# Causal attention: full banks of exponentials per step, and the causal mask of one-head diagonal units moved into VectorE's row maximum

## What was changed

Three things are changed. The narrow key blocks of a step are laid side by side, so that a step has nine blocks of four pieces of 512 columns (ten in the first step of a layer) in place of twelve of 128 to 512; each block has one quarter of the buffer of exponentials in turn. A query-major unit that holds one head (384 or 512 keys wide) is no longer masked by a matmul: VectorE adds a mask from SBUF and takes the maximum in one instruction, whose elementwise result nobody reads. Units of two and four heads keep the matmul. The rest of the diff carries the counts of blocks and pieces through the waits; GpSimd's small tasks are hung behind masked blocks in place of key tiles.

```diff
+def by_matmul(u):
+    _, _, _, share, _, diagonal = SU[u]
+    return diagonal and share > 1
...
+LATER_BLOCKS = [((0, 0),), ((0, 1),), ((1, 0), (3, 0)), ((4, 1),), ((2, 0), (6, 1)), ((1, 1),), ((5, 1), (7, 1)), ((2, 1),), ((3, 1),)]
+RING_OF_BLOCKS = 4
...
+def spans(s, q):
+    found, at = [], 0
+    for kt, part in blocks(s)[q]:
+        lo, hi = max(CH * part, P * kt), CH * (part + 1)
+        found.append((kt, part, lo, hi, at))
+        at += hi - lo
+    return found
...
+        def exponentials(S, q):
+            own, at = divmod((block_base(S) + q) % RING_OF_BLOCKS, 2)
+            return pt[:, own, :, CH * at:CH * at + CH]
...
             def query_major(l, s, u):
...
-                                     start=True, stop=not diagonal)
-                    if diagonal:
+                                     start=True, stop=not by_matmul(u))
+                    if by_matmul(u):
                         last = pe.matmul(out_b[:, c0 + width - P:c0 + width], identb, mask_q, start=False, stop=True)
...
             def key_major(l, s, q, j):
...
+                for kt, part, lo, hi, at in spans(s, q):
+                    diagonal = lo == P * kt and not masks_after(l, s)
+                    last = pe.matmul(out_b[:, at:at + hi - lo], key_stack(l, s)(j)[0:rows, P * kt:P * kt + P],
+                                     query_columns(s, slice(0, rows), j, lo, hi), start=True, stop=not diagonal)
...
             def attention(l):
...
-                        if last_quad(S, q) is not None:
-                            act.wait_ge(pv_done, last_quad(S, q) + 1)
+                        wait(act, pv_done, block_base(S) + q - RING_OF_BLOCKS + 1)
+                        act.activation(exponentials(S, q)[:, j, 0:width_of(s, q)], bank[KM_BANKS[i % len(KM_BANKS)]][:, 0:width_of(s, q)], ACT.Exp,
                                        scale=1 / np.sqrt(D)).then_inc(p_ready, 1)
...
             def maximum(l, s, u):
...
+                if diagonal and not by_matmul(u):
+                    wait(dve, su_used, added_before(S, u))
+                    dve.tensor_tensor_reduce(unread[ADDED.index(u) % 2][:, 0:width], src, later_keys[:, CH - width:CH], 1.0, LEAST, ALU.add, ALU.max, to).then_inc(su_used, 1)
+                else:
+                    dve.tensor_reduce(to, src.rearrange("p (j k) -> p j k", j=share), AX.X, ALU.max).then_inc(su_used, 1)
```

More of the change, by code:

```diff
@@ L63 @@
 NEG = -1e30
+LEAST = -3e38
 ROWS = 96
@@ L89 @@
 SU = score_units()
+def by_matmul(u):
+    _, _, _, share, _, diagonal = SU[u]
+    return diagonal and share > 1
 NSU = len(SU) + 1
 FIRST_HALF = sum(qt < HALF for qt, *_ in SU)
[L94 to L103, removed]
-def last_of(s, part):
-    return max(n for n, (_, a) in enumerate(quads(s)) if a == part)
@@ L111, in queries @@
[L111 to L133, removed]
+FIRST_BLOCKS = [((0, 0),), ((1, 0), (3, 0)), ((2, 0),),
+                ((0, 1),), ((1, 1),), ((4, 1),), ((2, 1),), ((5, 1), (7, 1)), ((6, 1),), ((3, 1),)]
@@ new lines, with blocks @@
+LATER_BLOCKS = [((0, 0),), ((0, 1),), ((1, 0), (3, 0)), ((4, 1),), ((2, 0), (6, 1)), ((1, 1),), ((5, 1), (7, 1)), ((2, 1),), ((3, 1),)]
+HALF_BLOCKS = 3
+HALF_PIECES = 4 * HALF_BLOCKS
+FIRST_PIECES = 4 * len(FIRST_BLOCKS)
+RING_OF_BLOCKS = 4
+def blocks(s):
+    return LATER_BLOCKS if s else FIRST_BLOCKS
+def spans(s, q):
[5 more added lines that the diff above has]
+    return found
@@ new lines, in width_of, with diagonals, masked_blocks, block_base @@
+def width_of(s, q):
+    return sum(hi - lo for _, _, lo, hi, _ in spans(s, q))
+def diagonals(s, q):
+    return [at for kt, _, lo, _, at in spans(s, q) if lo == P * kt]
+def masked_blocks(s):
+    return [q for q in range(len(blocks(s))) if diagonals(s, q)]
+def last_of(s, part):
+    return max((q, i) for q, block in enumerate(blocks(s)) for i, (_, a) in enumerate(block) if a == part)
+def block_base(S):
+    return len(LATER_BLOCKS) * S + (len(FIRST_BLOCKS) - len(LATER_BLOCKS)) * len(range(0, S, STEPS))
@@ L136, in unit_base, with piece_base, place_of_block, added_before @@
+def piece_base(S):
+    return 4 * block_base(S)
+def place_of_block(i):
+    return next((s, i - block_base(s)) for s in reversed(range(STEPS)) if i >= block_base(s))
 def unit_base(S):
     return NSU * S - len(range(0, S, STEPS))
+ADDED = [u for u in range(len(SU)) if SU[u][5] and not by_matmul(u)]
+def added_before(S, u):
+    at = ADDED.index(u) - 2
+    if at >= 0:
+        return unit_base(S) + ADDED[at] + 1
+    return unit_base(S - 1) + ADDED[at] + 1 if S else 0
 def units_behind_pieces(l, lead):
-    work = np.array([[queries(s, n // 4)[1] - queries(s, n // 4)[0] + P for n in range(PIECES)] for s in range(STEPS)], float)
@@ L146, in units_behind_pieces @@
-    at = (np.arange(STEPS)[:, None] + np.cumsum(work, 1) / work.sum(1)[:, None]).flatten()
+    work = [np.array([width_of(s, n // 4) + P for n in range(4 * len(blocks(s)))], float) for s in range(STEPS)]
+    at = np.concatenate([s + np.cumsum(w) / w.sum() for s, w in enumerate(work)])
     cost = np.array([share * width + P for _, _, _, share, width, _ in SU] + [4 * CH], float)
@@ L163, in units_behind_pieces @@
         for u, t in enumerate(s - 1 - lead + through):
-            while at[n] < t - 1e-9 or u > 1 and n < PIECES - 1:
+            while at[n] < t - 1e-9 or u > 1 and n < FIRST_PIECES - 1:
                 n += 1
@@ L170 @@
 BEFORE_PIECES = (20, 31)
-SECOND_AT = (HALF_PIECES - 1, 9)
+SECOND_AT = (HALF_PIECES - 1, 7)
 SECOND_BY = 0.98
@@ L281, in program @@
         mhalf = sb("mhalf", [P, TC], F32)
-        cst = sb("cst", [P, 5, P], F32)
-        before_it, all_ones = cst[:, 3, :], cst[:, 4, :]
-        ident = cst[:, 0, :]
+        cst = sb("cst", [P, 8, P], F32)
+        later_keys = cst[:, 0:4, :].rearrange("p a m -> p (a m)")
+        ident, before_it, all_ones = cst[:, 4, :], cst[:, 6, :], cst[:, 7, :]
         cstb = sb("cstb", [P, 3, P], BF16)
-        identb, mask_q, mask_k = cstb[:, 0, :], cstb[:, 1, :], cstb[:, 2, :]
+        mask_q, identb, mask_k = cstb[:, 0, :], cstb[:, 1, :], cstb[:, 2, :]
         bias_a = sb("bias_a", [P, 3], F32)
@@ L343, in program @@
                      for m, (n, shape) in enumerate((("idf", [P, TT, 2]), ("ssum", [P, 4, TT]))))
+        unread = [nc.alloc_sbuf_tensor_at(f"unread{n}", [P, CH], F32, offset=base[1] + (28 + 2 * n) * kb) for n in range(2)]
         few = nc.alloc_sbuf_tensor_at("few", [P, 6, NEXP], F32, offset=at + 6144)
@@ L655, in attention @@
                     if s == STEPS - 1:
-                        sp.wait_ge(st_ready, PIECES * S)
+                        sp.wait_ge(st_ready, piece_base(S))
                         load_unit(l, 1)
@@ L671, in attention @@
                 spread_inverses(S, 1)
-                sp.wait_ge(st_ready, PIECES * STEPS * (l + 1))
+                sp.wait_ge(st_ready, piece_base(STEPS * (l + 1)))
                 load_unit(l, 2)
@@ L752, in mask_exponentials @@
                 S = step_no(l, s)
[L753 to L759, removed]
-                            pool.affine_select(block, block, [[0, 4], [1, P]], ALU.is_ge, 0.0, base=0, channel_multiplier=-1).then_inc(masked, 1)
[L761 to L770, removed]
@@ L772, in last_step @@
-            def last_step(l, kt):
-                if kt == 0:
+                for i, q in enumerate(masked_blocks(s)):
+                    if masks_after(l, s):
+                        own = exponentials(S, q)
+                        pool.wait_ge(p_ready, piece_base(S) + 4 * q + 4)
+                        for at in diagonals(s, q):
+                            block = own[:, :, at:at + P]
+                            pool.affine_select(block, block, [[0, 4], [1, P]], ALU.is_ge, 0.0, base=0, channel_multiplier=-1).then_inc(masked, 1)
+                    if s == 0 and q == HALF_BLOCKS - 1:
+                        zero_inverses(l)
+                        if l == 0:
+                            split_weights(1, rt_h[:, :, :], rt_l[:, :, :], P)
+                    if S == 1:
+                        count = len(masked_blocks(s))
+                        add_bias(TT * i // count, TT * (i + 1) // count)
+                    if s == STEPS - 1:
+                        last_step(l, i)
+                    elif s and i in DIVIDE_BEHIND:
+                        divide(l, s - 1, DIVIDE_BEHIND.index(i))
@@ L775, in last_step @@
+            def last_step(l, i):
+                if i == 0:
                     split_unit(l, 0)
-                if kt == 1:
+                if i == 1:
                     divide(l, STEPS - 2, 0)
-                if kt == 2:
+                if i == 2:
+                    divide(l, STEPS - 2, 1)
+                if i == 3:
                     split_unit(l, 1)
[L780 to L784, removed]
+                if i == 4:
+                    rstds(2 * l + 1, 0, 2)
@@ L825, in split_expert @@
                 if e == 0:
-                    pool.wait_ge(pv_done, NQ * STEPS * (f + 1))
```

(77 more changed lines are left out.)

## What the kernel has to compute

```python
x = x + attn_a(layernorm(x))      # one key/value head for 16 query heads
x = x + ffn(layernorm(x))
x = x + attn_b(layernorm(x))      # 16 key heads, ALiBi bias, the gate mask of its own
x = x + ffn(layernorm(x))

scores = einsum('bnhd,bmd->bhnm', q, k) / sqrt(16)
scores = where(triu(ones(n, n), 1), -inf, scores)      # causal
attn = softmax(scores)                                  # row maximum, exponentials, division by the sum
out = einsum('bhnm,bmd->bnhd', attn, v)
```

## The kernel as it stood

| | |
|---|---|
| median of 3 runs | 1051.63 us |
| span of the profiled execution | 1051.1 us |
| TensorE matmul busy | 997.1 us (95%), 6818 instructions |
| VectorE busy | 759.5 us (72%), 1564 instructions |
| ScalarE busy | 589.0 us (56%), 1262 instructions |
| GpSimd busy | 410.8 us (39%), 434 instructions |
| mean granted clock of TensorE | 0.987 |

### One profiled run, no edit

One profiled execution on the slowest core, in us unless ns is written; L12 is line 12 of the kernel. 1 busy time (PEld: TensorE's weight loads), 2 busy tenths in 40 slices (PEclk: granted clock), 3 DMA queues, 4 the chain that ended last, 5 costly groups with the idle time before them and its releaser, 6 DMA issues.

```text
span 1051.1 us, 19787 instructions
## 1 busy us (share of the span) xinstructions
PE 997.1 (95%) x6818; PEld 638.7 (61%) x6818; DVE 759.5 (72%) x1564; ACT 589.0 (56%) x1262; POOL 410.8 (39%) x434
## 2 busy tenths in 40 slices
PE   4899999999999999999999999999999999999998
PEld 3533333433348889988886434343343588899887
DVE  6788888888547686447878888888883558764575
ACT  4525776777764335653344657677777643456432
POOL 3420544322443507725743102323234362274470
PEclk9869999999999999999999999999999999999999
DMA  4721212110114415644249533234401152256351
GB/s 133 193 41 30 47 42 43 39 43 13 28 28 149 142 46 155 188 116 118 79 112 227 107 51 57 50 72 74 76 12 44 42 201 60 73 179 165 119 180 51
DMA packets 66755, 95.23 MB, mean 91 GB/s; under 512 B 19669, under 2 KB 50821, under 8 KB 64599
## 3 DMA queue, kind: packets, MB, share of 16 engines
q1 hardware_dynamic: 46645, 52.54, 18.5%
q10 hardware_dynamic: 13100, 22.53, 8.8%
q0 software_dynamic: 6912, 18.88, 7.0%
HBM read 66.59 MB, written 26.67 MB: 89 GB/s over the span
## 4 chain that ended last, share of the span: by engine, by line
PE 74%; DVE 13%; ACT 4%; DMA 3%; issue 3%; POOL 2%; SPq 1%; ACTq 0%; DVEq 0%; POOLq 0%
PE o_ps L1055 14%; PE st_ps L1037 11%; PE su_ps L996 7%; PE st_ps L245 7%; PE st_ps L246 7%; PE st_ps L247 6%; DVE mab L1677 4%; PE st_ps L996 3%; PE o_ps L1195 3%; PE su_ps L1195 3%; PE su_ps L1101 2%; ACT pt L1403 2%; PE st_ps L1230 2%; PE su_ps L1000 2%; DVE xn L1561 1%
## 5 line engine op out<-in xcount | busy, mean ns | idle before, releaser
L1403 ACT ACTIVATE pt<-st_ps 128x512 f32<-128x512 f32 (+3 forms) x768 | 329.0, 495 | 174.4 <-PE st_ps L1037 117.4
L1037 PE MATMUL st_ps<-qs,ks 99*128 99x512 bf16 (+9 forms) x768 | 245.0, 332 | 9.6 <-ACT pt L1403 7.0
L760 POOL TENSOR_SCALAR_AFFINE_SELECT pt<-pt 128x512 f32<-128x512 f32 x120 | 76.2, 635 | 351.5 <-ACT pt L1403 351.5
L1677 DVE TENSOR_REDUCE mab<-su_ps 128x1 f32<-128x512 f32 (+3 forms) x302 | 190.0, 659 | 23.4 <-PE su_ps L1000 16.2
L996 PE MATMUL su_ps<-ks,qs 102*128 102x512 bf16 (+7 forms) x538 | 162.3, 331 | 4.7 <-DVE mc L1677 2.7
L1055 PE MATMUL o_ps<-pt,vp 128*32 128x512 f32 (+3 forms) x1536 | 163.7, 501 | 1.9 <-POOL pt L760 1.0
L1037 PEld LDWEIGHTS st_ps<-qs,ks 99*128 99x128 bf16 (+2 forms) x768 | 73.7, 98 | 116.0 <-ACT pt L1403 65.0
L841 POOL DMA_INDIRECT rows_in<-rows,source x80 | 79.0, 987 | 97.5 <-DVE source L1937 73.7
L1677 DVE TENSOR_REDUCE mab<-st_ps 128x1 f32<-128x512 f32 (+2 forms) x152 | 100.2, 660 | 13.7 <-PE st_ps L1000 10.6
L1429 ACT CAST hh<-hf 128x512 fp32r<-128x512 f32 x64 | 39.7, 621 | 124.4 <-DVE hf L1892 124.4
L996 PEld LDWEIGHTS su_ps<-ks,qs 96*128 96x128 bf16 (+1 forms) x538 | 52.8, 99 | 84.0 <-DVE mab L1677 48.5
(11 more groups left out here) (230 smaller groups left out, 2031.4 us busy)
## 6 DMA issues: line engine op xcount, KB each, us to landing
wu_raw<-w_units_dram SPq DMA_DIRECT2D x32, 384.0 KB, 3.2
outs<-rows_out ACTq DMA_DIRECT2D x40, 256.0 KB, 2.7
q_parts<-hml SPq DMA_DIRECT2D x16, 384.0 KB, 3.4
wexp_raw<-w_units_dram SPq DMA_DIRECT2D x16, 384.0 KB, 7.2
inv<-inverses SPq DMA_DIRECT2D x128, 32.0 KB, 1.8
rows<-xn SPq DMA_DIRECT2D x8, 512.0 KB, 6.6
qs<-q_parts ACTq DMA_DIRECT2D x10, 384.0 KB
k_parts<-hml SPq DMA_DIRECT2D x8, 384.0 KB, 2.5
```

The costliest lines, as they stand in the source:

```text
L760: pool.affine_select(block, block, [[0, 4], [1, P]], ALU.is_ge, 0.0, base=0, channel_multiplier=-1).then_inc(masked, 1)
L1037: last = pe.matmul(bank[KM_BANKS[n % len(KM_BANKS)]][:, lo - CH * part:hi - CH * part], key_stack(l, s)(j)[0:rows, P * kt:P * kt + P], que ...
L1403: act.activation(exponentials(s, q, lo, hi)[:, j, :], bank[KM_BANKS[i % len(KM_BANKS)]][:, lo - CH * part:hi - CH * part], ACT.Exp, scale= ...
L1677: dve.tensor_reduce(to, bank[SU_BANKS[n % len(SU_BANKS)]][:, 0:share * width].rearrange("p (j k) -> p j k", j=share), AX.X, ALU.max).then_ ...
```

## Forecast, written ahead of the run

The prediction took TensorE to bound the steady attentions, VectorE close behind. Masks -15, packing -3, bank waits +3 and first units +3 made about -12 us, so 1040 us, range 1028 to 1055.

## Timing with the edit

New time over old: 0.9832, so faster.

The changed kernel takes 1034.99 us (median of 4 runs, 1031.64 to 1036.5) against 1051.26 us for the kernel before (median of 4 runs): a ratio of 0.9832, 95% interval 0.981 to 0.9855, or 16 us less.

The account below looks back on a forecast made before the run.

Parts of the forecast that it names:

- That TensorE is the limit: Steady part of both attentions: TensorE busy 29.70 of 30 us and 39.65 of 40 us, VectorE close behind at 85%.
- Masks, 15 us at most: TensorE, 16 steps: removing 256 mask matmuls, each costing 0.06 us between starts, saves 15 us at most.
- Packing, 3 us: Attention steps: 36 exponentials in place of 48 and fewer short pieces waiting for a bank save 3 us, a guess.
- VectorE's price: Fused add and maximum takes 700 to 800 ns, some 0.1 us more each, 1.6 us a step; slack holds it in steady steps.
- The waits for a unit's bank: Steady steps: VectorE's added work brings a few more waits for a unit's bank, costing about 3 us in all.
- The 2 to 3 us foretold for the first units of each layer: First units of each layer, ahead of the pieces, where VectorE sets the pace: its added work costs 2 to 3 us outright.
- The strongest way to the other side: Fused instruction takes about 1.0 us, not 0.68, adding 5 us a step; VectorE limits, about 1070 us; slower by over 0.3%: 0.15.

## Looking back

### Why the prediction was right in its sum and wrong in its terms

The larger part of the gain does not come of the removal of mask matmuls but of a longer reuse distance in the buffer of exponentials, which frees ScalarE and TensorE from waiting for each other. With the packed blocks alone the kernel was 10 us faster (ratio 0.9902, 0.9876 to 0.9929), and with nothing but that buffer used as a ring of four blocks, 9 us (0.9912, 0.9895 to 0.9928). With the masks alone on VectorE it was 6 us faster (0.9945, 0.9928 to 0.9961). Packing, which contains the ring, and the masks add up to about the measured 16 us (0.9832); the prediction had 12.

In what follows a unit is a matmul of scores whose row maxima VectorE takes, a piece a matmul of scores whose exponentials ScalarE takes. "Twelve steps" are the steady ones of the sixteen, six in each attention. Waits of TensorE are estimated from the distances between its matmuls' starts: what lies above the shortest tenth of the distances of the same kind of pair.

- **That TensorE is the limit, busy for 29.70 of 30 us.** The busy time was read as if no wait were left to win back. The ring alone took away no instruction of TensorE and shortened the twelve steps from 354.0 to 349.0 us and the last stretches of the two attentions, behind those steps, from 77.5 to 72.3 us. The waits ahead of pieces in the twelve steps fell from 10.6 to 2.0 us. Busy time counts each matmul to its modelled end, 0.38 us for one that is followed by another after 0.22 us, so waits shorter than such a tail, some 0.16 us, do not show in it.
- **Masks, 15 us at most, as 256 times 0.06 us.** The distance is right: a unit of one head is now followed after 0.22 us in place of 0.28. The sum did not come: masks alone gave 5.0 us in twelve steps where the count makes 11.5 us, and beside the packed blocks 7.6 us (342.5 to 334.9). The matmuls themselves did cost 10.9 us less, but most of the rest became waits: with the masks alone the waits ahead of pieces, for banks that ScalarE empties, rose from 10.6 to 14.9 us; beside the packed blocks those ahead of units, for banks that VectorE empties, rose from 8.5 to 13.2 us.
- **Packing, 3 us, called a guess.** This is the step that failed by most. Packing alone shortened the twelve steps by 11.5 us and the last stretches, in which no units of a next step fill the gaps, by 10.4 us in both, so 22 us before the exits, of which it gave back 13.4 us there. About half is the ring (10 us): in the kernel before ScalarE waited 47.8 us in all for products with the values, because three of the last four blocks of a step reused a quarter of the buffer after two blocks while those products run two blocks behind. The prediction did not read that wait of ScalarE, nor the old assignment of quarters in the diff.
- **VectorE's price, 0.1 us for each fused maximum, some 6 us in all.** The price of the fused instruction is next to nil. It took 687 ns where the plain maximum took 681, and the next starts 0.61 us after it, as with the plain one; the read of the accumulator, 83 ns, lies beside the start of the next. VectorE's busy time over the whole span rose by 0.5 us with the masks alone (759.5 to 760.0) and by 1.6 us beside the packed blocks (748.6 to 750.2), where 256 times 0.1 us would be 26. The Trainium skill ("VectorE: DVE Perf Modes", section "Two Vector instructions with no wait between them") says that an operation which also writes out its accumulator is two instructions; the trace agrees, and here the second does not delay the next. With the fused maximum replaced by the plain one in the first attention, the kernel kept its time (0.9819 against 0.9832, intervals overlapping). The waits for a unit's bank that the prediction put beside it, 3 us, did come, as 4.7 us in the twelve steps, but of TensorE's faster pace and not of a slower VectorE: with the plain maximum put back in the first attention they stayed at 13.2 us. The 2 to 3 us foretold for the first units of each layer are not seen in the first attention, whose first transposition of maxima started at 97.3 us in place of 97.8 (96.5 with the masks alone).
- **The strongest way to the other side, a fused maximum of 1.0 us that makes VectorE the limit.** It did not come about: 0.69 us. The step that it set this against was taken as about 28 us; it was 29.6 us (177.6 us for six).
- **What was not foreseen: the exits,** from ScalarE's last copy of an output to the end of the 16 matmuls of the projection behind it. The projections of the first batch hang in the last step behind piece numbers, 10 to 31. With 48 pieces a step these end at two thirds of it; with 36 they reach nearly to the end. The projections, the statistics and the normalising slid towards the end of the step, VectorE's reciprocal of the sums started 5.9 us after the sums were sent in place of 1.9 us, and TensorE idled 4.30 us at the end of the first attention and 3.4 us at the second. The exits of both took 23.1 us in place of 10.6. With these tasks and two small ones of GpSimd put back to the same share of the work the kernel was 7 us faster than the changed one (0.9762 against 0.9832), and the exits took 12.8 us.

So a gain of packing before the exits that was seven times the guess, a loss at the exits of 12 us that was not in the sum, masks worth about half and a price of the fused instruction that was not there came out at 16 us, near the 12 foretold. That the sum held is luck: these errors cancelled.

### What to carry to other kernels

A busy share of 99% with modelled tails did not show here that TensorE was saturated; look at who waits for its results and at the distance, in blocks, after which a buffer is used again, compared with how far its readers run behind. An engine that is freed of work gains only what the next wait leaves of it, here half of the masks' cost. When the number of pieces in a stage changes, every task that is hung behind a piece number moves within the work: convert such numbers to shares of the work, and look at the end of the stage first.

### What the runs showed of the hardware

The accumulator's read after a fused VectorE operation starts together with the next operation (both at 180.38 us) and adds nothing to the distance between the starts of the two operations (0.61 us).

After TensorE's 4.3 us of idle time at the exit, its granted clock was 0.70 of full speed in the mean from 306.5 to 312.2 us, a mix of the levels 1.2 and 2.4 GHz, and the 16 matmuls took 5.41 us; in the kernel before, with 16 transposes just ahead and no idle time, they took 3.62 us at 1.00. The rows of the changed kernel and of the one before (us; busy of PE, PEld, DVE, ACT, POOL; clock; DMA):

```profile
306.50:312.20 5.70, 5.51 (x18) 4.52 (x19) 3.39 (x8) 0.00 (x0) 0.00 (x0) 0.70 0.08 24
```

```profile
315.90:319.60 3.70, 3.70 (x19) 3.29 (x18) 2.84 (x6) 2.28 (x4) 0.00 (x0) 1.00 0.04 4
```

The Trainium skill ("TensorE: Matmul & The Clock Gate", section "Part 1: The HAM clock gate") says that the clock is held low unless recent activity has released it; the row agrees. With the tasks of the last step put back, and 0.88 us of idle time, the 16 matmuls took 3.72 us. So the idle time at this exit cost more than itself, 1.8 us more.
